# A fifteenth tile computed as rounded and low parts, its low part on GpSimd, with fewer pair buffers and a changed order of use

### What is the reference?

```python
e = jnp.stack([tbl_f[ids[:, f]] for f in range(32)], axis=1)      # 1024 x 32 x 64
h, finals = e, []
for i in range(2):                                                # W0: 128x1024, W1: 128x2048
    z = jnp.einsum('bhd,bmd->bhmd', h, e).reshape(batch, H * M, dim)
    out = relu(jnp.einsum('bcd,oc->bod', z, W[i]) + b[i][None, :, None])
    if i == 0:
        h = out[:, :64, :]
        finals.append(out[:, 64:, :])
    else:
        finals.append(out)
z = jnp.sum(jnp.concatenate(finals, axis=1), axis=-1)
h = jnp.concatenate([z, dense_ctx], axis=1)
h = relu(h @ W_top1 + b_top1)
h = relu(h @ W_top2 + b_top2)
y = h @ W_top3
```

### Which lines change?

The first tile of a0 is split too, with its low part on GpSimd. Three buffers for single rounded tiles replace two, two sets of low pairs replace three; rounded pairs keep three and single low tiles two. ScalarE rounds a0 after b2 and does the second half of its sums after a3 instead of before a2. TensorE uses a0's low part after b2's, and a2's low part before a3's high part.

```diff
-L1_USES = [("b", 0), ("a", 0), ("b", 1), ("b", 3), ("b", 2), ("a", 1), ("a", 2), ("a", 3)]
+L1_USES = [("b", 0), ("b", 1), ("b", 3), ("b", 2), ("a", 0), ("a", 1), ("a", 2), ("a", 3)]
-POOL_LOWS = {("b", 0): 2, ("b", 1): 2, ("b", 2): 2, ("l0", 1): 2}
+POOL_LOWS = {("b", 0): 2, ("b", 1): 2, ("b", 2): 2, ("a", 0): 1, ("l0", 1): 2}
 DVE_LOWS = {("a", 1): 1, ("a", 2): 2, ("a", 3): 1, ("l0", 0): 2}
...
-PARTS = 3
-SINGLES = 2
+HIGHS, LOWS = 3, 2
+HIGH_ONES, LOW_ONES = 3, 2
...
-        def parts(c, unit):
+        def high_of(c, unit):
             if SPLIT[unit] == PAIR:
-                r, last = place(cut_units, PARTS, c, unit)
-                return high[r], low[r], last
-            r, last = place(single_units, SINGLES, c, unit)
-            return high_one[r], low_one[r], last
+                r, last = place(cut_units, HIGHS, c, unit)
+                return high[r], last
+            r, last = place(single_units, HIGH_ONES, c, unit)
+            return high_one[r], last
+
+        def low_of(c, unit):
+            if SPLIT[unit] == PAIR:
+                r, last = place(cut_units, LOWS, c, unit)
+                return low[r], last
+            r, last = place(single_units, LOW_ONES, c, unit)
+            return low_one[r], last
...
                 low_part(c, ("b", 1))
                 low_part(c, ("b", 2))
+                low_part(c, ("a", 0))
                 if exists(after(ahead(c))):
                     gather(after(ahead(c)))
...
                 high_use(c, ("b", 0), acc1, start=True)
                 high_use(c, ("b", 1), acc1)
                 low_use(c, ("b", 0), acc1)
-                whole_use(c, ("a", 0))
+                high_use(c, ("a", 0), acc1)
                 high_use(c, ("b", 2), acc1)
                 low_use(c, ("b", 1), acc1)
                 high_use(c, ("a", 1), acc1)
                 whole_use(c, ("b", 3))
                 low_use(c, ("b", 2), acc1)
+                low_use(c, ("a", 0), acc1)
                 low_use(c, ("a", 1), acc1)
                 high_use(c, ("a", 2), acc1)
+                low_use(c, ("a", 2), acc1)
                 high_use(c, ("a", 3), acc1)
-                low_use(c, ("a", 2), acc1)
                 low_use(c, ("a", 3), acc1, stop=True)
...
                 high_part(c, ("b", 2))
+                high_part(c, ("a", 0))
                 if exists(after(c)):
                     sums0(after(c), 0, CHUNK // 2)
                 high_part(c, ("a", 1))
-                if exists(after(c)):
-                    sums0(after(c), CHUNK // 2, CHUNK)
                 high_part(c, ("a", 2))
                 if exists(ahead(c)):
                     lift(ahead(c))
                 high_part(c, ("a", 3))
+                if exists(after(c)):
+                    sums0(after(c), CHUNK // 2, CHUNK)
                 if exists(after(c)):
                     spread_b(after(c))
```

More of the change, by code:

```diff
@@ L81, in dlrm_tower @@
         cut = [sb(f"cut{r}", [128, PAIR, COLS]) for r in range(RING_CUT)]
[L82 to L85, removed]
+        high = [sb(f"high{r}", [128, PAIR, COLS], f32r) for r in range(HIGHS)]
+        low = [sb(f"low{r}", [128, PAIR, COLS], f32r) for r in range(LOWS)]
+        high_one = [sb(f"high_one{r}", [128, 1, COLS], f32r) for r in range(HIGH_ONES)]
+        low_one = [sb(f"low_one{r}", [128, 1, COLS], f32r) for r in range(LOW_ONES)]
         squares = cut[RING_CUT - 1][0:FIELDS, 1, :]
@@ L338, in low_part @@
             def low_part(c, unit):
-                h, l, last = parts(c, unit)
+                h, _ = high_of(c, unit)
+                l, last = low_of(c, unit)
                 if last:
@@ L648, in high_use @@
                 n = SPLIT[unit]
-                high_p, _, _ = parts(c, unit)
+                high_p, _ = high_of(c, unit)
                 pe.wait_ge(high_made, count(split_units, c, unit))
@@ L659, in low_use @@
                 n = SPLIT[unit]
-                _, low_p, _ = parts(c, unit)
+                low_p, _ = low_of(c, unit)
                 if unit in POOL_LOWS:
@@ L745, in high_part @@
             def high_part(c, unit):
-                h, _, last = parts(c, unit)
+                h, last = high_of(c, unit)
                 if last:
```

### What does the profiler show before the change?

How to read it: one execution, slowest core, us unless ns; L and a number is a source line. 1 busy time by engine, 2 the same in 40 slices (tenths; PEclk the granted TensorE clock), 3 DMA queues, 4 the chain that set the end, 5 groups by cost and what they waited for, 6 DMA issues and landing times.

```text
span 1988.3 us, 27624 instructions
## 1 busy us (share of the span) xinstructions
PE 1972.2 (99%) x7110; PEld 1338.4 (67%) x7110; DVE 1912.4 (96%) x976; ACT 1719.6 (86%) x3219; POOL 1503.3 (76%) x891
## 2 busy tenths in 40 slices
PE   8999999999999999999999999999999999999999
PEld 3567667677677676676676676676676676676664
DVE  5999999999999999999999999999999999999982
ACT  4898898898998988988988988988988988988972
POOL 3687787787787787787787787787887877877850
PEclk9999999999999999999999999999999999999999
DMA  7654554545554554554555554545545545545520
GB/s 226 212 177 177 202 174 174 206 171 174 203 176 172 206 175 173 206 175 173 205 175 174 206 174 175 204 175 176 201 173 179 194 176 180 191 177 180 202 75 1
DMA packets 106340, 355.10 MB, mean 179 GB/s; under 512 B 25938, under 2 KB 66802, under 8 KB 82131
## 3 DMA queue, kind: packets, MB, share of 16 engines
q1 hardware_dynamic: 96050, 343.34, 47.7%
q0 software_dynamic: 8192, 8.40, 2.7%
q10 hardware_dynamic: 2080, 3.17, 0.5%
HBM read 313.12 MB, written 16.78 MB: 166 GB/s over the span
## 4 chain that ended last, share of the span: by engine, by line
PE 98%; ACT 1%; DMA 0%; POOL 0%; ACTq 0%; issue 0%; POOLq 0%
PE acc L638 95%; PE acc L627 1%; PE acc L698 1%; PE h_a L731 1%; PE acc L731 1%; PE h_b L731 1%; DMA w_sb<-in_w_whole 0%; ACT high L751 0%; POOL low L345 0%; ACT acc L795 0%; ACT h_b L769 0%; ACT h_a L786 0%; PE acc L633 0%; ACT x L877 0%; ACTq L738 0%
## 5 line engine op out<-in xcount | busy, mean ns | idle before, releaser
L345 POOL TENSOR_TENSOR low<-cut,high 128x1024 fp32r<-128x1024 f32 x504 | 1198.5, 2413 | 365.0 <-DVE low L562 303.1
L751 ACT ACTIVATE high<-cut 128x2048 fp32r<-128x2048 f32 x378 | 720.3, 1923 | 58.7 <-PE acc L638 47.7
L638 PE MATMUL acc<-whole,w_sb 128*128 128x512 f32 x1512 | 679.2, 592 | 0.0
L638 PE MATMUL acc<-high,w_high 128*128 128x512 f32 x1512 | 495.7, 409 | 3.1 <-ACT high L751 3.1
L638 PEld LDWEIGHTS acc<-whole,w_sb 128*128 128x128 f32 x1512 | 285.8, 189 | 286.5 <-issue 271.3
L638 PE MATMUL acc<-high,w_low 128*128 128x512 f32 x1512 | 468.8, 391 | 0.0
L638 PE MATMUL acc<-low,w_high 128*128 128x512 f32 x1512 | 458.7, 425 | 1.4 <-POOL low L345 1.4
L638 PEld LDWEIGHTS acc<-low,w_high 128*128 128x128 f32 x1512 | 284.1, 188 | 114.0 <-issue 47.4
L638 PEld LDWEIGHTS acc<-high,w_high 128*128 128x128 f32 x1512 | 284.8, 188 | 91.7 <-issue 31.1
L638 PEld LDWEIGHTS acc<-high,w_low 128*128 128x128 f32 x1512 | 284.4, 188 | 62.6
L333 POOL DMA_INDIRECT gath<-in_tables,rows_sb x256 | 254.1, 993 | 69.3 <-issue 59.1
(11 more groups left out here) (64 smaller groups left out, 1429.0 us busy)
## 6 DMA issues: line engine op xcount, KB each, us to landing
front<-x_twice SPq DMA_DIRECT2D x126, 1024.0 KB, 5.5
back<-x_twice SPq DMA_DIRECT2D x63, 2048.0 KB, 8.8
x<-x_twice SPq DMA_DIRECT2D x63, 512.0 KB, 3.8
x_twice<-gath SPq DMA_DIRECT2D x256, 64.0 KB, 1.6
squares_parts<-squares_high SPq DMA_DIRECT2D x504, 32.0 KB
squares_parts<-squares_low SPq DMA_DIRECT2D x252, 32.0 KB
gath<-in_tables,rows_sb POOLq DMA_INDIRECT x256, 5.9
back<-x_twice SPq DMA_DIRECT2D x8, 256.0 KB, 8.6
```

The lines of the kernel that those rows point to most:

```text
L345: op = pool.tensor_tensor(l[:, e, :], made(c, unit)[:, e, :], h[:, e, :].bitcast(f32), ALU.subtract)
L638: last = pe.matmul(acc[:, cols], w, x[:, cols], start=start, stop=stop)
L751: act.activation(h[:, 0:n, :], made(c, unit)[:, 0:n, :], ACT.Copy).then_inc(high_made, 1)
```

### What were the times without the change?

| what | value |
|---|---|
| time, median of 3 | 1989.98 us (1989.93 to 1990.4) |
| profiled execution, its own time | 1990.17 us |
| its span | 1988.3 us, granted TensorE clock 0.999 |
| TensorE busy | 1972.2 us (99%) |
| VectorE busy | 1912.4 us (96%) |
| ScalarE busy | 1719.6 us (86%) |
| GpSimd busy | 1503.3 us (76%) |
| chain that ended last | TensorE 98%, of it line L638 95% |
| GpSimd's low part (L345), waiting for VectorE's (L562) | 303.1 us in 61 waits |
| ScalarE's relu of layer 1 (L805), waiting for TensorE | 148.5 us in 63 waits |
| GpSimd's low part of one tile (L345) | 2413 ns, 504 of them |

### What was predicted before the run?

TensorE bounded the kernel before, with VectorE a hair behind and the limit after the change. The period was to fall by 0.16 to 0.17 us in 63 chunks, 10 to 11 us, giving 1979.5 us, range 1972 to 1985 us.

### Faster or slower?

New time over old: 1.0013, so close to no change.

The changed kernel takes 1992.97 us (1991.94 to 1993.92, 20 runs), the kernel before 1990.41 us (1989.48 to 1992.4, 20 runs). The ratio is 1.0013, with a 95% interval of 1.0007 to 1.0019: slightly slower, where 1979.5 us and a range of 1972 to 1985 us were predicted. The profiled execution has a span of 1990.9 us at a granted clock of 0.999.

The account below looks back on a forecast made before the run.

Parts of the forecast that it names:

- TensorE saves 0.34 us a chunk on the tile: On TensorE, a0's first tile falls from 1.72 to 1.38 us: 0.34 us a chunk, 21 us in all.
- The 1969 us that TensorE alone would allow: Kernel time if only TensorE's saving of 21 us counted and VectorE did not become the limit.
- VectorE is the limit at about 0.17 us less than before, and the copy into h_a no longer holds it: VectorE's wait before layer 0's first product goes, as ScalarE's copy comes earlier; the period falls by 0.16 to 0.17 us.
- ScalarE's added rounding fits into its 2.3 us of wait: One more rounding of about 1.1 us a chunk fits ScalarE's 2.3 us wait for TensorE ahead of layer 1's relu.
- Two sets of low pairs are enough: Two sets of low pairs are free in time by order of use; the tightest, b0's, by under a microsecond.
- The added work on GpSimd fits into the 4.8 us that it waits for VectorE, and the later gathers still end before its last low pair is due: GpSimd's added low tile of 2.41 us fits its 4.8 us wait a chunk; later gathers end before its last low pair.
- The strongest way to the other side: Two sets or GpSimd's later gathers hold VectorE's b2 product half a microsecond a chunk: about 2005 us; slower given 0.06.
- the band of 0.2%: Outcome of a kernel time within 0.2% of the kernel before, chance 0.09.

### Why was the prediction wrong?

**The main cause.** A gather that GpSimd began while VectorE ran an operation with two SBUF inputs ended only after that operation had, and the added low part pushed two gathers of each chunk into exactly such operations. Before, GpSimd began three of its four gathers (0.95, 0.94, 0.95, 1.02 us) beside VectorE's products, whose one input lies in PSUM, and the fourth beside the first of VectorE's low parts, which have both inputs in SBUF. Then it waited 4.98 us for the rest of those low parts (timeline of the kernel before):

```profile
1018.05 1.22 DVE L562 TENSOR_TENSOR low_one<-whole,high_one 128x1024 fp32r<-128x1024 f32 x1
...
1019.05 1.02 POOL L333 DMA_INDIRECT gath<-in_tables,rows_sb  x1 [0.30 <-issue]
...
1022.52 2.28 DVE L562 TENSOR_TENSOR low<-cut,high 128x2048 fp32r<-128x2048 f32 x1
...
1025.05 4.78 POOL L345 TENSOR_TENSOR low<-cut,high 128x1024 fp32r<-128x1024 f32 x2 [4.98 <-DVE low L562]
...
1029.12 1.21 DVE L567 TENSOR_REDUCE feats<-acc 128x1024 f32 x1
...
1030.25 2.28 DVE L530 TENSOR_TENSOR cut<-h_b,back 128x2048 f32<-128x2048 f32 x1
```

The change put 2.36 us of low part ahead of the gathers. The third and fourth now began inside VectorE's low parts, ended 0.82 and 0.81 us after them, and took 1.89 and 3.03 us: 3.0 us more for a chunk.

What this costs is decided at the end of the fourth gather, because GpSimd's last low pair (the second one of l0) comes behind it, and VectorE's product of b2 can't start before that pair is done. Before, the pair began 0.25 us after VectorE's last low part (1024.80 to 1025.05) and was done 0.42 us ahead of the product. Now it begins 0.83 us after it (1027.42 to 1028.25), and the product waits 0.19 us (0.18 to 0.27 us over 57 chunks in the middle of the run). So the period goes round through both engines: 0.83 us, 4.78 us for the pair and 0.03 us to the product (medians of these chunks), and 24.37 us of VectorE from there to the end of its last low part (1003.05 to 1027.42) are 30.01 us. GpSimd shows no wait in these 30 us, but 3.0 us of its busy time are gathers held off.

With the low parts of VectorE given an input in PSUM, and the same number and size of operations, all gathers in the steady loop took 0.94 to 0.96 us and the kernel 1978.6 us instead of 1993.0. There the added low part does fit: GpSimd still waited 175.7 us in all for VectorE, 2.8 us a chunk. With a0's low part left out on GpSimd alone the kernel took 1979.4 us. (In neither are all low parts right: the one subtracts another tile, the other leaves a0's out.) Putting the gathers ahead of the added low part in GpSimd's list was not tried.

The SBUF — State Buffer page of the Trainium skill, section "Who interferes with whom", says that a VectorE instruction with two SBUF inputs contends with a GpSimd instruction that reads SBUF. The traces agree if a gather, which takes its row numbers from SBUF, is counted as such an instruction: five measured ends (two in the changed kernel, one in the kernel before, two with a0 used whole again) lie 0.80 to 0.82 us behind the end of the low part that was running, with 0.95 us for a gather that met none. In all 59 chunks between 100 and 1900 us of the changed kernel the third gather took 1.88 to 1.90 us and the fourth 3.03 to 3.04 us.

**Point by point.**

- *TensorE saves 0.34 us a chunk on the tile.* Right: in the changed kernel the tile's four rounded passes take from 1009.46 to 1010.36 us, 0.90 us, and its two low passes 0.46 us (half of the 0.93 us from 1021.83 to 1022.76 for the low passes of a0 and a1), instead of 1.72 us for the whole tile. The 1969 us that TensorE alone would allow were not reached by any kernel with this tile split; 1978.6 us was the lowest.
- *VectorE is the limit at about 0.17 us less than before, and the copy into h_a no longer holds it.* Right, but hidden: the wait is gone in the changed kernel, and with GpSimd out of the way the period (from one of VectorE's sums to the next) was 29.77 and 29.79 us, against 29.96 us before. The kernel then took 1978.6 and 1979.4 us, next to the 1979.5 us that were forecast.
- *ScalarE's added rounding fits into its 2.3 us of wait.* Right: with a0's low part left out on GpSimd, ScalarE was as busy as in the changed kernel (1798.2 and 1801.0 us), and the kernel took 1979.4 us.
- *Two sets of low pairs are enough.* Right: without the fifteenth split tile, but with the two sets and the new order, the kernel took 1990.7 us, a ratio of 1.0004 (0.9995 to 1.0014). With them and the fifteenth tile, but without its low part on GpSimd, VectorE's period of 29.79 us was reached.
- *The added work on GpSimd fits into the 4.8 us that it waits for VectorE, and the later gathers still end before its last low pair is due.* This step failed: the fourth gather ended 0.81 us after VectorE's last low part, and the pair began 0.83 us after it instead of 0.25. The step took a gather's 0.95 us as a constant, wherever the gather runs, and counted a wait as time in which any work can be done. The wait lay between 1020.07 and 1025.05 us, all of it while VectorE ran its low parts (1018.05 to 1024.80), apart from the last quarter microsecond, and a gather that begins inside a low part ends about 0.8 us after it. A sign was already in the trace of before: the fourth gather, which began while a1's low part still ran, took 1.02 us and ended 0.80 us after that operation. Another was in the kernel, where the wait is written out (`pool.wait_ge(dve_low_made, ...)` ahead of l0's last low part), although that low part reads nothing that VectorE's writes. What this wait is for is not on record; it keeps the low parts of the two engines from running side by side.
- *The strongest way to the other side, GpSimd's later gathers hold VectorE's product of b2, half a microsecond a chunk, 2005 us.* The right mechanism with too large a size and too small a chance; the outcome, 0.13% slower, lies in the band of 0.2% that was given 0.09. The product follows VectorE's sum after 1.32 us instead of 1.13, so it waits 0.19 us. That puts the period at 30.01 us, 0.05 us above the kernel before, and 63 times 0.05 is 3 us, near the 2.6 us measured. The 2005 us don't follow from the half microsecond either: 63 times 0.5 us on top of the forecast 1979.5 us are 2011 us.

### What carries over to other kernels?

Idle time of an engine is spare only for work that can run beside what the others do in it: before moving work into a wait, look at what runs on the engine that is waited for, and which input and memory it uses. An instruction that is held off shows as busy, not as a wait, so look for one operation whose duration grows with its place while its size stays (here 0.95, 1.89 and 3.03 us), and see whether its end has a fixed distance from another engine's. When a change gives no gain, ask which wait has lost its slack, not only which engine is busiest, and follow that wait round until it comes back to where it began.

### What did the runs show of the hardware?

A gather issued by GpSimd (an indirect DMA of 128 rows) that starts during a VectorE tensor_tensor with two SBUF inputs takes the rest of that operation and 0.82 us more; beside one with an input in PSUM it takes 0.95 us. The operation that begins after a gather doesn't hold it: the second gather of the chunk shown began at 1021.76, 0.02 us ahead of a2's low part and 0.11 us before a1's ended, and took 0.95 us.

GpSimd's own low parts, which also have two SBUF inputs, don't run freely beside VectorE's either. Near the end of the changed kernel, where no gathers are left between them, they meet:

```profile
1916.72 3.33 POOL L353 TENSOR_TENSOR low_one<-whole,high_one 128x1024 fp32r<-128x1024 f32 x1
1917.77 4.43 DVE L572 TENSOR_TENSOR low<-cut,high 128x2048 fp32r<-128x2048 f32 x1
```

The first takes 2.36 us in the chunk shown above, the second 2.28 to 2.30 us; here VectorE's ended 2.15 us after GpSimd's (1922.20 and 1920.05).
